# Second expert layer: who issues the blank rows, where a root stands, where the token's own row is added, and on how many queues the results are gathered

## The diff under test

The blank rows are issued by ScalarE, two behind each silu of tiles 8 to 11, and the row numbers for them are set by VectorE right after the last batch's slots. The norm's root on GpSimd stands ahead of the last two scatters of the third batch. A sorted row has one more column, 1 for a token's first choice and 0 for its second; ScalarE multiplies the tile's rows by it into `x_kept`, and VectorE adds that when it takes the down product out of PSUM, so the addition behind the gather goes away. One half of the gathers is issued by ScalarE, and ScalarE does the last scaling, with a shift that VectorE computes.

```diff
-XW = D + 2
+XW = D + 3
-            BLANK_AT = 14
+            BLANK_AT = 8
+            def gather(eng, k):
+                for w in range(RING):
+                    eng.wait_ge(y_stored[w], len(range(w, TILES, RING)) * 16)
+                eng.wait_ge(y_ready, NTILE)
+                eng.wait_ge(put_done, NTILE)
+                for b in range(B):
+                    lo = (k * B + b) * S
+                    eng.dma_start(y_got[k][:, b * TB:(b + 1) * TB, :],
+                                  y_rows[lo:lo + S, :].rearrange("(t p) d -> p t d", p=P)).then_inc(gathered[b], 16)
...
                 for t in range(RING, TILES):
-                    if t == BLANK_AT:
-                        blank_ends()
...
-                for b in range(B):
-                    gather(b)
+                gather(sp, 0)
...
+                    nc.gpsimd.memset(x_row[k][:, :, D + 2], 1.0 - k).then_inc(v_const, 1)
...
                 for t in range(TILES):
                     store(t)
-                    if 1 <= t <= 2:
-                        for i in range(TB):
-                            scatter(B - 2, TB * (t - 1) + i)
                     if t == 3:
                         norm_on_pool(pool, 3, B - 1)
+                    for i in {1: (0, 1, 2, 3), 2: (4, 5), 3: (6, 7)}.get(t, ()):
+                        scatter(B - 2, i)
...
+                def first_rows(t):
+                    w = t % RING
+                    act.wait_ge(x_loaded[w], (t // RING + 1) * 16)
+                    if t >= 2:
+                        act.wait_ge(y_done, t - 1)
+                    nc.scalar.activation(x_kept[t % 2][:, :], x_in[w][:, 0:D], ACT.Identity, scale=x_in[w][:, D + 2:D + 3])\
+                        .then_inc(x_kept_ready, 1)
+
+                def blank_end(e):
+                    act.wait_ge(pad_ready, 1)
+                    row = act.value_load(pad_row[0:1, e:e + 1], min_val=0, max_val=SORTED - P)
+                    nc.scalar.dma_start(x_sorted[bass.ds(row, P), :], a["blank_rows"][e * P:(e + 1) * P, :]).then_inc(cleared, 16)
+
+                def scale_rows(b):
+                    act.wait_ge(shift_ready, b + 1)
+                    for t in range(TB):
+                        row = y_got[0][:, b * TB + t, :]
+                        nc.scalar.activation(row, row, ACT.Identity, bias=shift4[:, b, t:t + 1], scale=rstd4[:, b, t:t + 1])\
+                            .then_inc(xn_ready[4], 1)
+
                 for t in range(TILES):
                     silu(t)
+                    first_rows(t)
+                    if BLANK_AT <= t < BLANK_AT + TB:
+                        for i in range(2):
+                            blank_end(2 * (t - BLANK_AT) + i)
...
+                gather(act, 1)
+                for b in range(B):
+                    scale_rows(b)
...
                     steps.did(nc.vector.tensor_tensor(total, total, y_got[1][:, b * TB:(b + 1) * TB, :], ALU.add))
-                    steps.settle()
-                    steps.did(nc.vector.tensor_tensor(total, total, x_tok[:, b * TB:(b + 1) * TB, :], ALU.add))
...
-                def scale_rows(b):
+                def shift_of(b):
                     dve.wait_ge(rstd_ready[4], b + 1)
-                    for t in range(TB):
-                        row = y_got[0][:, b * TB + t, :]
-                        nc.vector.tensor_scalar(row, row, mv4[:, b, t, 0:1], rstd4[:, b, t:t + 1],
-                                                ALU.subtract, ALU.mult).then_inc(xn_ready[4], 1)
+                    nc.vector.scalar_tensor_tensor(shift4[:, b, :], mv4[:, b, :, 0], -1.0, rstd4[:, b, :], ALU.mult, ALU.mult)\
+                        .then_inc(shift_ready, 1)
...
-                    nc.vector.tensor_scalar(y_out[w][:, :], down[:, 0:D], x_in[w][:, D + 1:D + 2], None, ALU.mult)\
-                        .then_inc(y_done, 1)
+                    dve.wait_ge(x_kept_ready, t + 1)
+                    nc.vector.scalar_tensor_tensor(y_out[w][:, :], down[:, 0:D], x_in[w][:, D + 1:D + 2], x_kept[t % 2][:, :],
+                                                   ALU.mult, ALU.add).then_inc(y_done, 1)
...
                     if t == 7:
                         find_slots(B - 1, sorting[B - 1])
+                        dve.wait_ge(route_step, sorting[B - 1].first + ROUTE_STEPS)
+                        nc.vector.tensor_copy(pad_row[:, :], start[0:1, 0, :]).then_inc(pad_ready, 1)
```

More of the change, by code:

```diff
@@ L193, in network @@
         v_stored, rden_ready, clipped = (sem(n) for n in ("v_stored", "rden_ready", "clipped"))
-        v_cur_ready = sem("v_cur_ready")
         scores_ready, exp_ready, probs_ready, pv_ready = (sem(n) for n in ("scores_ready", "exp_ready", "probs_ready", "pv_ready"))
@@ L213, in network @@
         down_ready = sem("down_ready")
-        ld_lead, lead_step, lead_ready = sem("ld_lead"), sem("lead_step"), sem("lead_ready")
+        ld_lead, lead_step = sem("ld_lead"), sem("lead_step")
         scaled_ready, mixed, setup, half_ready = sem("scaled_ready"), sem("mixed"), sem("setup"), sem("half_ready")
@@ L235, in network @@
         out_stored = sem("out_stored")
+        x_kept_ready, shift_ready = sem("x_kept_ready"), sem("shift_ready")
         def wait_apart(eng, semaphore, count):
@@ L1028, in network @@
             rstd4 = sb("rstd4", [P, B, TB], ctx=three)
-            COMBINE_STEPS = 2 + 2 * TB
+            shift4 = sb("shift4", [P, B, TB], ctx=three)
+            x_kept = [sb(f"x_kept{w}", [P, D], ctx=three) for w in range(2)]
+            COMBINE_STEPS = 1 + 2 * TB
             kb_, vb_, rb_, ones = (bank[0], bank[1]), (bank[2], bank[3]), bank[4], bank[5]
@@ L1066, in _ @@
                                  a["w2_1"][e].rearrange("(f p) d -> p f d", p=P)).then_inc(ld_ffn1, 16)
[L1068 to L1072, removed]
                 def rows_sorted(g):
@@ L1093, in load_rows @@
                     sp.dma_start(x_in[w][:, :], x_sorted[bass.ds(row, P), :]).then_inc(x_loaded[w], 16)
[L1095 to L1099, removed]
                 def store_out(b):
@@ L1104, in store_out @@
                         .then_inc(out_stored, 16)
-                def all_stored(tiles_done):
-                    for w in range(RING):
-                        sp.wait_ge(y_stored[w], len(range(w, tiles_done, RING)) * 16)
                 sp.wait_ge(owner_ready, 1)
@@ L1124, in _ @@
                     load_weights(t)
-                all_stored(TILES)
-                sp.wait_ge(y_ready, NTILE)
-                sp.wait_ge(put_done, NTILE)
-                for b in range(B):
-                    gather(b)
+                gather(sp, 0)
                 for b in range(B):
@@ L1165, in scatter @@
                         wait_apart(pool, gate_set, (b + 1) * 2)
+                        wait_apart(pool, v_const, B + 3)
                         wait_apart(pool, ids_set, (b + 2) * 2)
@@ L1574, in make_table @@
                     settle()
-                    if last:
-                        nc.vector.tensor_copy(pad_row[:, :], start[0:1, 0, :]).then_inc(pad_ready, 1)
                     did(nc.vector.tensor_tensor(cnt[:, 0:E8], start[0:1, 0, :], region[0:1, 0:E8], ALU.subtract))
@@ L1660, in combine @@
                     dve.wait_ge(gathered[b], 2 * 16)
-                    dve.wait_ge(tok_stored[3], b + 1)
                     steps.did(nc.vector.tensor_tensor(total, total, y_got[1][:, b * TB:(b + 1) * TB, :], ALU.add))
-                    steps.settle()
-                    steps.did(nc.vector.tensor_tensor(total, total, x_tok[:, b * TB:(b + 1) * TB, :], ALU.add))
                 def measure(b):
@@ L1761, in _ @@
                     if b:
-                        scale_rows(b - 1)
-                scale_rows(B - 1)
+                        shift_of(b - 1)
+                shift_of(B - 1)
 def _constants():
```

## What the kernel has to compute

```python
logits = x @ gate_w                       # 8 experts
top_logits, top_idx = top_k(logits, 2)
weights = softmax(top_logits)
for e in range(8):
    xe = x + dom[e]
    h = silu(xe @ W1[e]) * (xe @ W3[e])   # 512 wide
    out += w_dense[:, e] * (h @ W2[e])
x = layernorm(x + out)                    # the final output
```

## The kernel as it stood

| what | value |
|---|---|
| median of three runs | 654.62 us |
| the profiled execution: its time, its span | 655.06 us, 653.2 us |
| busy share of TensorE, VectorE, ScalarE, GpSimd | 74%, 69%, 43%, 33% |
| mean granted TensorE clock | 0.898 of full speed |
| SyncE issues the eight blocks of blank rows (L1071, L1072) | 530.54 to 541.04 us |
| GpSimd issues the eight scatters of the third batch, with two stores among them | 490.18 to 502.54 us |
| last result of a tile stored (landed) | 628.44 us |
| first and second batch's gathered rows taken up by VectorE | about 632.4 and 635.31 us |
| VectorE's last scaling of rows ends | 648.24 us |

### One profiled run, no edit

One profiled execution on the slowest core, in us unless ns is written; L12 is line 12 of the kernel. 1 busy time (PEld: TensorE's weight loads), 2 busy tenths in 40 slices (PEclk: granted clock), 3 DMA queues, 4 the chain that ended last, 5 costly groups with the idle time before them and its releaser, 6 DMA issues. The chain is left out here.

```text
span 653.2 us, 9452 instructions
## 1 busy us (share of the span) xinstructions
PE 481.2 (74%) x2826; PEld 307.7 (47%) x2835; DVE 450.7 (69%) x1165; ACT 279.4 (43%) x358; POOL 215.2 (33%) x202
## 2 busy tenths in 40 slices
PE   6778877876668996776778777685396876999820
PEld 3423444343326554323333433342386876899820
DVE  2758787675585664499999999999854732444346
ACT  2677777673211221566873683755321211112100
POOL 1620020202172102154435437637516361223221
PEclk9859999798697998698998899998599887999975
DMA  6587535000410000600000000004015455667642
GB/s 196 173 247 185 122 87 126 1 1 1 156 53 0 2 1 1 170 1 0 1 2 0 0 2 24 8 2 144 30 57 144 136 169 173 206 205 237 198 139 69
DMA packets 38566, 56.63 MB, mean 87 GB/s; under 512 B 6877, under 2 KB 27229, under 8 KB 38501
## 3 DMA queue, kind: packets, MB, share of 16 engines
q1 hardware_dynamic: 36244, 51.34, 27.6%
q0 software_dynamic: 2272, 4.69, 2.0%
HBM read 45.56 MB, written 11.52 MB: 87 GB/s over the span
## 5 line engine op out<-in xcount | busy, mean ns | idle before, releaser
L1302 PE MATMUL sc<-xe,w_now 128*128 128x128 f32 x624 | 82.7, 289 | 5.5 <-DVE xe L1696 3.9
L1302 PEld LDWEIGHTS sc<-xe,w_now 128*128 128x128 f32 x624 | 78.0, 203 | 7.7 <-DVE xe L1696 4.7
L285 POOL TENSOR_TENSOR rstd<-var_e,m_half 128x4 f32<-128x4 f32 x12 | 13.6, 1136 | 171.9 <-DVE var_e L267 171.8
L1430 ACT ACTIVATE sil<-sc 128x512 f32<-128x512 f32 x39 | 23.3, 597 | 108.3 <-PE sc L1302 105.3
L1195 POOL DMA_INDIRECT y_rows<-y_out,place x39 | 37.4, 958 | 96.9 <-DVE y_out L1719 95.7
L1143 POOL TENSOR_TENSOR num<-sum_ev,prods 128x512 f32<-128x512 f32 x32 | 40.5, 1266 | 79.6 <-issue 32.4
L1696 DVE TENSOR_SCALAR xe<-sc,dom 128x128 f32<-128x128 f32 x39 | 13.7, 351 | 69.8 <-PE sc L1291 67.5
L1248 PE MATMUL tail<-lent,num 128*128 128x128 f32 x256 | 38.8, 302 | 21.1 <-DVE num L1486 13.9
L480 PE MATMUL sc<-q_st,k_st 72*128 72x512 bf16 (+3 forms) x256 | 48.4, 324 | 5.9 <-DMA k_st<-k_split 4.8
L1235 PE MATMUL sc<-mix_v,lent 128*128 128x512 f32 x64 | 36.8, 659 | 20.1 <-DVE prods L1468 19.7
L1248 PEld LDWEIGHTS tail<-lent,num 128*128 128x128 f32 x256 | 34.8, 209 | 29.9 <-DVE num L1486 19.4
(11 more groups left out here) (235 smaller groups left out, 1015.3 us busy)
## 6 DMA issues: line engine op xcount, KB each, us to landing
w_now<-in_w SPq DMA_DIRECT2D x39, 512.0 KB, 4.0
k_st<-k_split SPq DMA_DIRECT2D x32, 96.0 KB
x_in<-x_sorted SPq DMA_DIRECT2D x39, 65.0 KB, 2.3
q_st<-q_split SPq DMA_DIRECT2D x16, 144.0 KB
w_all<-in_w SPq DMA_DIRECT2D x8, 256.0 KB, 5.3
num<-y_rows SPq DMA_DIRECT2D x8, 256.0 KB, 4.8
q_split<-part SPq DMA_DIRECT2D x4, 384.0 KB, 3.6
k_split<-part SPq DMA_DIRECT2D x4, 384.0 KB, 4.2
```

Of the source, the lines that this page charges most:

```text
L1302: ins = pe.matmul(to[:, f * P:(f + 1) * P], w_now[w][:, lo + f * P:lo + (f + 1) * P], xe[u][:, :], start=True, stop=True)
```

## A guess before measuring

TensorE was taken to bound the tile loop at 2.79 us a tile except where starved. Savings of 8.5 (blank rows), 2.5 (root) and 4.5 us (end) sum to 15.5 us, giving 639 us, range 634 to 645.

## Measured

Faster: a run takes 2.6% less time than it did.

The changed kernel takes 638.37 us (median of four runs, 635.34 to 640.47) against 655.2 us in the same session; the ratio is 0.9739, 95% interval 0.9706 to 0.9772. The profiled execution took 640.47 us, its span is 638.6 us, 14.6 us shorter than the 653.2 us of before.

The account below looks back on a forecast made before the run.

Parts of the forecast that it names:

- all three places: The blank rows in the tile loop, the norm's root, and the end; each was taken to set its stretch's end.
- the three terms of 8.5, 2.5 and 4.5 us: Predicted net savings at the blank rows, the root and the end, summing to 15.5 us.
- The blank rows would give 8.5 us: Ahead of tile 14: TensorE's 7.63 us idle time and the slow products behind it go; net about 8.5 us.
- 0.8 us being taken back by ScalarE's load: Tile loop: two blocks behind a silu cost ScalarE about 2.6 us, a little more than the tile leaves; 0.8 us deducted.
- The blocks land before tile 17 needs them: Tile loop: blank rows issued by ScalarE arrive before tile 17 needs them; no cost was counted.
- The root ahead of two scatters: Wait of 4.74 us for the normed rows: two scatters of 1.26 us each go behind the root, saving 2.5 us.
- The end would give 4.5 us net of 6.1: After the last result: four additions and three scalings leave VectorE's chain, 6.1 us; shifts and waiting leave about 4.5 net.
- The third scaling: At the end: one of three scalings of about 1.1 us each counted as leaving VectorE's chain.
- Two queues were to give back 0.4 us: Gathers at the end: both queues issuing gives back perhaps 0.4 us.
- some tenths: At the end: VectorE will now wait some tenths of a microsecond for the gathers, deducted from the saving.
- The extra pass on ScalarE and the wider operation on VectorE fit in idle time: In the tiles: the extra pass, some 0.3 us, and the wider VectorE operation fit in idle time.
- The strongest rival: Tile loop: ScalarE becomes the limit, 39 x 0.5 = 19.5 us more, 658 us; slower by over 1% had chance 0.02.

## Looking back

### Why the prediction was right, and where its terms were off

The forecast was 639 us (634 to 645); it came to 638.4 us, 2.6% faster. The mechanism was right in all three places where time was expected to go away. That the total fits so closely is in part luck: in the profiles the three terms of 8.5, 2.5 and 4.5 us measured 7.9 (8.5 with the slow product just behind its stretch), 3.2 and 3.9, so the misses cancel, and several costs inside them were put down to the wrong step. The profiled spans differ by 14.6 us and the medians by 16.8; no trace accounts for the other 2.2 us.

**The main cause is the eight blocks of blank rows.** SyncE issued them in one piece of 10.5 us (530.54 to 541.04) ahead of the load of tile 14's rows. At its start TensorE had loaded tiles for some 5.5 us more, so it idled 7.63 us from 536.01 us on. With ScalarE issuing the blocks, tile 11's up product to tile 14's takes 10.32 us instead of 18.17. Put back on SyncE in one piece, with the rest of the change kept, the stretch takes 18.23 us and the kernel 645.4 us (ratio to the kernel before 0.990); moved alone, with nothing else changed, it takes 10.08 us, and the kernel 647.1 against 656.2 us (ratio 0.984).

- *The blank rows would give 8.5 us, 0.8 us being taken back by ScalarE's load.* The stretch from tile 11's up product to tile 14's gave 7.85 us; counted to tile 15's, with tile 14's slow up product in it, as the forecast counted, 8.48. That this meets 8.5 is two misses that cancel. More went away than was counted: beside the wait of 7.63 us, 1.0 us of a down product and 0.6 of the up product, also 0.2 us of the turn of the rows and a gap of 0.38 us. And more came back: the weights of tiles 13 and 14 were 1.38 and 0.17 us late, 1.55 us where 0.8 was taken. The step that failed is the cause of this give-back. ScalarE's load did not cost it: only tile 9's silu was late, starting 2.02 us behind the start of its up product instead of 1.19, since ScalarE was issuing blank rows until about 517.7 us, and TensorE's wait ahead of tile 10 was no longer for it (2.04 against 2.09 us). The late weights are a matter of the transfer. Those of tile 13 were issued 1.96 us behind tile 11's up product in both traces; between 515 and 545 us a block of weights took 3.6 to 5.0 us from issue to landing, where it had taken 3.2 to 3.7, and from tile 10's up product to tile 14's the DMA engines were 76% busy instead of 48%. That the loads, blank rows and scatters in this shorter time slow each other fits that; no run separates them.
- *The blocks land before tile 17 needs them.* They did; the rows of tile 17, the first tile that waits for them, cost TensorE nothing.
- *The root ahead of two scatters would give two scatters of 1.26 us, 2.5 us.* The direction and the place were right; it gave 3.2 us (3.0 when it was put back, with the kernel at 640.5 us). The wait shrank by 2.34 us, and the term left out that the slow products behind it also shrink: the turning of the normed rows from 1.11 to 0.66 us, the up product after it from 3.62 to 3.25, the next down product from 1.46 to 1.33.
- *The end would give 4.5 us net of 6.1.* It gave 3.9. VectorE's chain from the first addition to the fourth variance went from 13.7 to 8.7 us, which is the four additions with their gaps (2.9 us) and two scalings (2.2 us), less two shifts that hardly show. With the own row's additions put back alone, the end grew by 2.9 us. Four things were off.

  The third scaling was counted with 1.1 us, but it had run on VectorE while GpSimd took the fourth batch's root (646.06 to 647.09 us), so taking it away gave nothing.

  Two queues were to give back 0.4 us, and they cost 1.1: the first batch's rows came 7.43 us behind the last result instead of 6.36, and 7.1 to 7.5 us in all five kernels that gather over two queues, against 6.2 to 6.5 in the three that use one. With one queue in the otherwise changed kernel the end was 0.7 us shorter in the trace; the timed runs can't tell (ratio 0.976 against 0.974).

  From the fourth root to the end of the last scaling it takes 2.20 us instead of 1.15: ScalarE takes 1.6 us to scale a batch where VectorE took 1.1, and begins the fourth only when it has finished the third.

  And the final handshake behind the last store was 1.1 us shorter, which the forecast did not count: SyncE waits there for TensorE's queue 1.4 us in all six traces in which ScalarE scales, and 2.5 us in the two in which VectorE does. Why is open.

  The sum of the forecast doesn't close by its own terms either: 6.1 us less 0.8 for four shifts, plus 0.4, leaves 4.5 only if the "some tenths" of waiting are 1.2 us.
- *The extra pass on ScalarE and the wider operation on VectorE fit in idle time, so no tile grows.* Nothing contradicts it. The pass takes 0.39 us a tile, VectorE's operation with three operands 0.34 us as the one with two did, and from tile 14's up product to the last result it took 79.60 us against 79.58, from tile 15's 76.74 against 76.09. With the pass left out and the own row added at the end the 25 tiles took 80.21 us, not less, and the kernel 644.2 against 656.2 us. This stretch varies by 4 us from trace to trace, so a cost of some tenths in all would not show. The strongest rival, a ScalarE that becomes the limit, makes every tile half a microsecond longer and gives 658 us, finds nothing in the traces.

Cutting the blank rows into pieces was not enough by itself. Spread over four tiles on SyncE, two blocks ahead of each load, they made a tile cost SyncE 4.9 us of issuing against TensorE's 2.79; the stretch took 13.72 us, between 10.32 and 18.23, and the kernel 643.8 us. These blocks began 5.7 us later than ScalarE's. So it is shown that pieces on SyncE still starve TensorE there, and not shown that they would at earlier tiles, where SyncE waits for buffers.

That two queues can delay the first of several transfers agrees with the Trainium skill, "Trainium Kernel Development and Optimization", Key Constraints: DMAs from different issuing engines run on the same 16 DMA engines and interleave, and issuing from several engines "only saves the sequencer's issue time". In the trace of the change the DMA engines were nine tenths busy from about 2.3 us behind the first issue on, at about 290 to 350 GB/s, and the first batch was usable 4.8 us behind it (3.9 us in the kernel with one queue). The Trainium skill, "DMA: Bandwidth & Descriptors", Queues, rings and completion order, says that each engine goes round between the queues it has work for packet by packet. If later batches' bytes come in among the first one's in this way, the first lands later. The traces fit that but don't show single packets.

### What to carry to other kernels

Count what the engine that loads the ring spends per tile on issuing, all its other DMAs included: once that exceeds the tile's compute time (here 4.9 against 2.79 us), the ring only postpones the starvation. Spreading the extra issues helped less here than giving them to an engine that waits anyway. When such an idle time goes, expect part of it back from what now runs at the same time, here the weights. If the consumer works batch by batch, look at when the first batch lands, not at when all have; a second queue moved the first one back by about a microsecond, and VectorE waited for none of the later ones. And before an operation is counted as taken off a chain, look at what ran beside it: the third scaling had been hidden behind a root on GpSimd.

### What was not expected of the hardware

The same idle time is not always followed by slow products. Ahead of tile 10's up product TensorE waits 1.9 to 2.1 us in all eight traces; in four the product then takes 3.64 to 3.68 us and in four 2.05 us. Two of them, TensorE's timeline of the change and of the kernel with the blank rows alone:

```profile
520.83 3.68 PE L1294 MATMUL sc<-xe,w_now 128*128 128x128 f32 x16 [2.04 <-DVE xe L1710]
```

```profile
525.97 2.05 PE L1294 MATMUL sc<-xe,w_now 128*128 128x128 f32 x16 [1.92 <-DVE xe L1694]
```

The granted clock in those products was 0.51 to 0.53 in the first, which is the level of 1.2 GHz, and 1.00 in the second, 2.4 GHz. So 1.6 us come or go by that alone. What decides between the two is open. The stretch of the blank rows is measured from tile 11 on for this reason.
